# Local attention of a two-layer decoder: attend() moved ahead of the arguments matmuls in the rounds that build a denominator, and all normalisers moved to the start of a later round

### What does this kernel compute?

```python
def _genetic_fitness(g):                       # g: 4, 16 heads, 1024, 32
    dot = jnp.einsum('bhid,bhjd->bhij', g, g)
    corr = dot / (nrm[..., :, None] * nrm[..., None, :] + 1e-08)
    corr = (corr * m + 1.0) / 2.0              # m: j <= i and j >= i - 128
    gene_means = jnp.mean(corr, axis=3)
    denom = gene_means + 0.5
    sum_inv = jnp.sum(1.0 / denom, axis=2, keepdims=True)
    gene_fitness = 1.0 / (denom * sum_inv)
    masked = corr * gene_fitness[..., None] * m + (1.0 - m) * NEG
    return jax.nn.softmax(masked, axis=-1)
out = jnp.einsum('bhij,bhjd->bhid', _genetic_fitness(g), v)
```

### What does the change do?

In a late round TensorE now runs `attend(x)` ahead of the wait for the denominator and of `arguments(p)`, and `attend(x + 1)` ahead of `arguments(p + 1)`. In the other rounds its order is as before. On ScalarE every `normaliser` now stands at the start of the round after the one whose `attend` made its pair; before, only that of a chunk's first pair did, and the others stood between `tanh(p + 1)` and `exp(s + 1)` of their own round.

```diff
@@ block.tensor @@
                     if there(p - 4):
                         gather(p - 4)
                         gather(p - 3)
-                    if there(p) and late:
+                    if there(x):
+                        attend(x)
+                    if there(p):
                         for n, h in chains:
                             if n is not None:
                                 e.wait_ge(s_den.sem, s_den.at(4 * n + 2 * h + 2))
-                        arguments(p)
-                    if there(x):
-                        attend(x)
-                    if there(p):
-                        arguments(p + 1)
+                        arguments(p if late else p + 1)
                     if there(x):
                         attend(x + 1)
+                    if there(p) and late:
+                        arguments(p + 1)
@@ block.scalar @@
                 for s in ROUNDS:
-                    p, x = s + AHEAD, s - LAG
-
-                    first = lambda x: there(x) and x // 2 % HG == 0
-                    if first(x - 2):
-                        normaliser((x - 2) // 2)
+                    p, x = s + AHEAD, s - LAG - 2
+                    if there(x):
+                        normaliser(x // 2)
                     for h in range(2):
                         n = at_chunk(p, G + HG * h)
                         if n is not None:
...
                         exp(s)
                     if there(p):
                         tanh(p + 1)
-                    if there(x) and not first(x):
-                        normaliser(x // 2)
                     if there(s):
                         exp(s + 1)
```

### What did one profiled run look like?

How to read it: one execution, slowest core, us unless ns; L and a number is a source line. 1 busy time by engine, 2 the same in 40 slices (tenths; PEclk the granted TensorE clock), 3 DMA queues, 4 the chain that set the end, 5 groups by cost and what they waited for, 6 DMA issues and landing times. The chain is left out here.

```text
span 2850.7 us, 39066 instructions
## 1 busy us (share of the span) xinstructions
PE 2644.2 (93%) x14094; PEld 1608.4 (56%) x14094; DVE 1940.7 (68%) x3503; ACT 802.1 (28%) x1239; POOL 799.2 (28%) x795
## 2 busy tenths in 40 slices
PE   7999988999998999679888859999999999999996
PEld 3444544555554455335445526777777777777774
DVE  4788404666666344268888737888888888888884
ACT  1111312333332233267777601111111111111110
POOL 1222104544553333356666411111111111111000
PEclk9999999999999999889999979999999999999998
DMA  5344130000000233323233430111111111111111
GB/s 161 132 161 154 60 109 1 1 1 1 1 1 0 79 101 102 91 91 91 84 88 90 144 76 25 44 45 43 43 43 43 44 44 45 44 45 44 41 37 33
DMA packets 220884, 177.07 MB, mean 62 GB/s; under 512 B 40171, under 2 KB 185579, under 8 KB 219670
## 3 DMA queue, kind: packets, MB, share of 16 engines
q1 hardware_dynamic: 183710, 147.87, 17.3%
q10 hardware_dynamic: 36984, 26.71, 3.5%
HBM read 90.51 MB, written 52.43 MB: 50 GB/s over the span
## 5 line engine op out<-in xcount | busy, mean ns | idle before, releaser
L1974 PE MATMUL bank<-tiles,tl_XQT 128*128 128x512 f32 (+1 forms) x768 | 331.7, 575 | 7.5 <-DMA tl_XQT<-tl_QB 4.8
L1989 PE MATMUL bank<-tiles,tl_HT 128*128 128x512 f32 x704 | 317.8, 607 | 20.2 <-DMA tl_HT<-tl_tmp 20.2
L1979 PE MATMUL bank<-tiles,tl_XQT 128*128 128x512 f32 (+1 forms) x768 | 317.9, 557 | 0.0
L1989 PEld LDWEIGHTS bank<-tiles,tl_HT 128*128 128x128 f32 x704 | 225.2, 324 | 97.2 <-issue 30.2
L1974 PEld LDWEIGHTS bank<-tiles,tl_XQT 128*128 128x128 f32 x768 | 232.5, 310 | 73.9 <-issue 16.3
L1979 PEld LDWEIGHTS bank<-tiles,tl_XQT 128*128 128x128 f32 x768 | 236.7, 308 | 65.6
L1477 POOL TENSOR_SCALAR_AFFINE_SELECT tiles<-tiles 128x512 f32<-128x512 f32 x256 | 173.0, 678 | 194.5 <-ACT tiles L1650 138.3
L1927 POOL TENSOR_TENSOR tl_rs<-tl_ve,mhalf 128x1 f32<-128x1 f32 x32 | 17.7, 552 | 593.0 <-DVE tl_ve L2082 593.0
L2023 ACT ACTIVATE tl_HQ<-bank 128x512 f32<-128x512 f32 (+1 forms) x96 | 54.0, 562 | 427.5 <-PE bank L1974 405.7
L1710 DVE SCALAR_TENSOR_TENSOR tiles<-tiles,bank 128x1024 f32<-128x1024 f32 (+1 forms) x128 | 141.6, 1147 | 4.9 <-PE bank L1559 2.7
L1919 POOL TENSOR_TENSOR tl_rs<-tl_ve,mhalf 128x1 f32<-128x1 f32 x32 | 19.9, 623 | 426.6 <-DVE tl_ve L2064 426.6
(11 more groups left out here) (287 smaller groups left out, 5069.8 us busy)
## 6 DMA issues: line engine op xcount, KB each, us to landing
tl_HT<-tl_tmp SPq DMA_DIRECT2D x256, 44.0 KB, 1.9
tl_HT<-tl_tmp ACTq DMA_DIRECT2D x256, 44.0 KB, 1.9
fp_weights<-space_quant ACTq DMA_DIRECT2D x33, 256.0 KB, 2.2
X<-in_x SPq DMA_DIRECT2D x8, 1024.0 KB, 11.9
v<-la_VS SPq DMA_DIRECT2D x32, 256.0 KB, 2.3
unit_g<-la_GH SPq DMA_DIRECT2D x32, 256.0 KB, 2.9
unit_gT<-la_GT SPq DMA_DIRECT2D x32, 256.0 KB, 3.2
la_GN<-unit_g SPq DMA_DIRECT2D x128, 64.0 KB, 2.2
```

Of the source, the lines that this page charges most:

```text
L1974: mm = e.matmul(bank[(2 * q) % 3][:, 0:w], chunk(XQT[n % 2], c), WgT[q][:, :, c, :], start=(c == 0), stop=(c == C - 1))
L1979: mm = e.matmul(bank[(2 * q + 1) % 3][:, 0:w], chunk(XQT[n % 2], c), WuT[q][:, :, c, :], start=(c == 0), stop=(c == C - 1))
L1989: mm = e.matmul(bank[DOWN][:, :], chunk(HT, q), WdT[:, q, :], start=(q == 0), stop=(q == IC - 1))
```

### How fast was the old version?

| what | us |
|---|---|
| median of three executions (lowest, highest) | 2854.47 (2852.49, 2855.91) |
| the profiled execution, its time | 2852.49 |
| its span in the trace | 2850.7 |
| TensorE matmul busy over the span | 2644.2 (93%) |
| VectorE busy | 1940.7 (68%) |
| ScalarE busy | 802.1 (28%) |
| GpSimd busy | 799.2 (28%) |

### What was predicted before the run?

The prediction took chains hopping between engines in program order to bound the local attention; per chunk plus 2.0, 1.3 and about 1.5, less 1.6, gave 3.2 us, for 16 chunks 51 us, so 2905 us, range 2858 to 2945.

### Faster or slower?

The edit cost 1.1% of the run time.

| kernel | median us | lowest to highest | ratio to before (95% interval) |
|---|---|---|---|
| before | 2854.05 | 2852.49 to 2855.91 | |
| changed | 2884.01 | 2883.23 to 2886.68 | 1.0106 (1.0089 to 1.0124) |

The change costs 30 us, 1.1%, well clear of the spread. The profiled execution spans 2880.9 us against 2850.7, also 30 us more, and all of it lies in the local attention: the first `scores` starts at 1245.6 and the last at 1667.3 us, 421.7 us apart; before they were 1244.3 and 1635.9, 391.6 us apart.

What follows compares the result with a forecast made beforehand.

Steps and rivals of the forecast that it cites:

- What bounds the stage: In the local attention no engine is saturated; chains that hop between engines in program order set the round time.
- The wait that is filled: In one late round, TensorE's denominator wait hides part of `attend(x)`: 1.6 us filled, against about 1.3 us later `tanh(p)`.
- The late round without a wait: There `attend(x)` stands ahead of `arguments(p)`, so `tanh(p)` starts 2.0 us later.
- The normalisers: Behind `exp(s + 1)`, they come about 1.02 us later in three rounds of four; about 1.5 us a chunk remains after slack.
- The count: In the local attention, 3.2 us for each of 16 chunks, 51 us in all.
- The way to the faster side: ScalarE's idle 22% absorbs all slips and the filled wait is kept: 2854 less 21, 2833 us; chance of faster 0.12.

### Why the kernel became slower, and where the prediction was right and wrong

The cause of the measured 30 us: both moves delay ScalarE's steps in the chain that leads from one round's scores to the next round's, in rounds where this chain is the limit. `attend(x)` ahead of `arguments(p)` holds back a tanh in a late round in which TensorE had no wait to fill, and the normaliser behind an exponential holds back VectorE's `out` and the scores behind it. The distance between ScalarE's denominators, of which a chunk has two, gives the steady time of a chunk: it went from 25.16 to 27.57 us. Kernels with parts of the change split this: minus 0.53 us for TensorE's new order in the one late round where it had waited (the waiting round, p % 8 = 4), plus 1.36 for it in the other late round, plus 0.93 for the normaliser that is moved out of that other round, plus 0.65 for the other two together with TensorE's new order. The sum is 2.41 us. The 2884.01 us lie inside the prediction's range (2858 to 2945) and 21 us below its 2905.

- **What bounds the stage.** The prediction held that chains from engine to engine set the round time, and not a busy engine. With the change all engines are less busy (ScalarE 70.11 us of 100 against 78.22) and the stage is 30 us longer. That was right for the half of the chunk that became slower, behind the late round without a wait: VectorE waited 2.66 us for a normaliser there before the change and 4.79 us with it, the next `out` came 7.77 us after the denominator instead of 5.47, and the rest of that half stayed at 6.9 us. It was wrong for a part of the other half: behind the late round in which TensorE had waited, VectorE was busy for 6.86 of the 7.10 us from one `out` to the next before the change, and waited for nobody. The Trainium skill (PSUM — Partial Sum Buffer, section Engine vs sequencer instructions) states that ScalarE's and VectorE's queues are strictly first in, first out; the trace agrees, the held-back tanh pushes every later ScalarE step behind it, and the normaliser starts 2.53 us after the next `dots` where it started 0.46 us after them.
- **The wait that is filled.** The prediction saw that TensorE waits for the denominator, 1.6 us, in only one late round of a chunk. It credited this wait against 1.3 us for a later tanh, 0.3 us net. With TensorE's order changed in that round alone the kernel took 2846.41 us, 7 us less than before, 0.53 us a chunk. The direction came out, but this step failed in its mechanism, and the near size is luck. TensorE's wait was not in the chain that set the time, so filling it gave nothing, and the tanh came 1.46 us later at no cost. What became shorter are two steps of VectorE, the busy engine of that stretch: 0.69 us each instead of 0.93 and 1.00. GpSimd's masks, which wait for that tanh, had run beside both steps and now began only 0.2 us before the end of the second.
- **The late round without a wait.** The prediction put 2.0 us a chunk on it, the whole time of `attend(x)`. The runs give 1.36: with the order of before put back in that round alone the changed kernel took 2865.53 us, 18.5 less, or 1.35 us a chunk. This is the largest of the mis-sized terms. A wait that stood later in the same round goes away: ScalarE now idles 1.85 us ahead of `tanh(p)`, but the 0.42 us that it idled ahead of `tanh(p + 1)` are gone, which leaves 1.43.
- **The normalisers.** The prediction took 1.5 us a chunk, as half of three delays of 1.02. The size is nearly right (0.93 and 0.65, 1.58 together), the reasoning isn't: the delays aren't shared out evenly. With one of the three moved alone the kernel took 2866.64 us and its shortest chunks were as long as with all three moved (26.09 us). The other two cost something only in company of TensorE's new order. In the old order VectorE was still at its own work when the late normaliser came; in the new order that work is 0.55 us shorter, and VectorE waits 0.55 us for the normaliser instead, so the gain of the point above is lost again.
- **The count.** The prediction multiplied by all 16 chunks, 3.2 us each, 51 us. The local attention has 32 denominators and 31 intervals between them, two to a chunk, and 27 of them show the change. The first three (10.9, 9.4 and 10.9 us, against 10.8, 9.3 and 10.9) lie ahead of the first late round that has an `attend`, and the last (11.4 us in both) is the same too. That makes 13.5 chunks, and 13.5 times 2.41 is 32.5 us; the first and the last denominator lie 414.2 us apart against 382.2, 32.0 more. So of the 21 us by which 2905 was too high, the chunk's sum (0.8 us too much) accounts for about 11 (13.5 times 0.8), and the count for about 8 (2.5 times 3.2). The last 2 lie at the ends of the stage: from the last denominator to the last `scores` it took 26.7 us with the change and 28.4 before, for a reason that is not shown.
- **The way to the faster side.** The prediction's strongest rival was that ScalarE's idle 22% would absorb the slips. It did not: in the slower half ScalarE's idle time is time in which it waits for the chain that it is part of. Where slips did cost nothing, behind the waiting round, it was VectorE's own work that covered them and not ScalarE's idle share.

The two halves of the change, taken apart, cost 9.2 and 17.6 us, which nearly add up to 30 (TensorE's order alone gave 2862.68 us, ScalarE's alone 2871.07). That is a coincidence: ScalarE's order alone includes about 5.6 us from TensorE's lower clock, which the changed kernel doesn't have in the stage, and at full clock the two parts cost 0.83 and 0.93 us a chunk apart and 2.41 together. No run of its own shows how the 0.65 us divides between the two normalisers concerned, but the traces do: 0.63 us is the delay of VectorE's `out` in the round behind the waiting one (p % 8 = 6), and from there to the next denominator it is 5.5 us in all these kernels. That the masks beside them are what makes VectorE's inverse steps longer was not tested by a run either; it is read from the traces, in which the steps that ran wholly beside masks were always the long ones.

### What carries over to other kernels?

When work is pulled ahead to fill a wait, look at each instance of the wait in the timeline, and ask whether anything waits in turn for the engine that waits. Of the two late rounds of a chunk one had a wait of 1.64 us, and filling it gave nothing, since another engine was busy throughout; the other had none and lost 1.36 us. Ask which engine the overtaken instruction feeds, since 2 us of TensorE work put ahead of 0.39 us of it delayed a whole ScalarE round. When a kernel gains, check that it gains where it was meant to: the 0.53 us came from two VectorE steps that no longer ran beside GpSimd's. And take a steady period per round from the trace, half by half: it resolved 0.1 us effects and interactions that the total time, with a changing clock in it, would have hidden.

### What did the runs show of the hardware that was not expected?

Two VectorE steps of the same shape, each from two 128x512 f32 tiles in SBUF, the two of VectorE's inverse, took 0.68 to 0.69 us where GpSimd was idle beside them or busy for at most their last 0.2 us, and 0.93 and 1.00 us (at times up to 1.1) where GpSimd's masks ran beside them throughout. Where the masks ran beside them for about half of the time, both lengths occur. This holds in all eight kernels; ScalarE was busy beside them in both cases.

With the normalisers moved and TensorE's order as before, TensorE's wait for the denominator grew from 1.64 to 2.15 us, and after one such wait its granted clock fell to 0.50 (1.2 GHz) for 3.4 us, so that eight matmuls took 1.08 instead of 0.60 us. It isn't so after every one: behind the wait of the same length that ended at 1417.16 the clock stayed at 1.00. Of 13 such waits 8 had a fall at their end or within 1.3 us behind it; with one more normaliser deferred alone, where the wait is also 2.15 us, it was 9 of 13. Over 1250 to 1600 us the granted clock was 0.97 with all normalisers moved, 1.00 in the kernel before, whose longest such wait was 1.64 us, and 1.00 in the changed one, though TensorE is less busy there (82.49 us of 100 against 88.42): its idle time there comes in 89 pieces over 0.3 us, none over 1.54, against 28 before. The Trainium skill (TensorE: Matmul & The Clock Gate, section What's actually happening) states that the lower clock is the default and that activity releases it; the falls behind an idle time here agree with that.
